# Attention weighing in 64x64 tiles, staggered by halves, with three score buffers in a ring

## What was changed

All matmuls of attention become 64x64. The weighing of a group is split in two halves of four matmuls, each over one half of the keys for the values and the other half for the denominators; the second half of a group is issued after the scores of the next iteration. The scores have three PSUM buffers, in a ring that also serves the q and k projections and the first two output projections. Both projections of a quarter are issued at its end. The exponentials have four buffers in SBUF instead of three.

```diff
-        if hp + 1 < NP and kt == 2 * qd + 1:
-            at.setdefault(gg, []).append(len(order))
-            order.append(("k", hp + 1, qd))
         if hp + 1 < NP and last_of_quarter(gg):
-            at.setdefault(gg, []).append(len(order))
-            order.append(("q", hp + 1, qd))
+            at.setdefault(gg, []).extend([len(order), len(order) + 1])
+            order.extend([("k", hp + 1, qd), ("q", hp + 1, qd)])
...
+def ring_slots():
+    slot, before, last = {}, {}, {}
+    def take(item, allowed):
+        k = min(allowed, key=lambda i: last.get(i, (-1, None))[0])
+        slot[item], before[item] = k, last.get(k, (-1, None))[1]
+        last[k] = (len(slot), item)
+    for gg in range(NG + LAG + 1):
+        w = gg - LAG - 1
+        if gg < NG:
+            take(("scores", gg), (0, 1, 2) if w < FIRST_PROJ else (0, 1))
+        for n in SMALL_AT.get(w, []):
+            take(("small", n), (0, 1, 2))
+        if w in (FIRST_PROJ, SECOND_PROJ):
+            take(("proj", (FIRST_PROJ, SECOND_PROJ).index(w)), (2,))
+    return slot, before
...
-            ps_s = [psum(m, f"ps_s{i}", [128, 2, 512]) for i in range(2)]
+            ring = [psum(m, f"ring{i}", [128, 2, 512]) for i in range(3)]
...
-            def weigh_values(gg):
...
-                E.wait_ge(a_exp, gg + 1)
...
-                for s in range(2):
-                    E.matmul(ps_o[64 * s:64 * s + 64, j:512], v_sb[:, hp, kt, 64 * s:64 * s + 64],
-                             p_sb[:, gg % 3, s, 0:n], start=first, stop=last)
-                for s in range(2):
-                    mm = E.matmul(ps_den[64 * s:64 * s + 64, j:512], ones_bf[:], p_sb[:, gg % 3, s, 0:n],
-                                  start=first, stop=last)
+            def weigh_half(gg, crossed, opens, closes):
+                hp, qd, kt = GROUPS[gg]
+                n, j = columns(gg)
+                for r in range(2):
+                    rows = slice(64 * r, 64 * r + 64)
+                    for s in range(2):
+                        cols = slice(64 * s, 64 * s + 64)
+                        if (r == 0) != crossed:
+                            mm = E.matmul(ps_o[cols, j:512], v_sb[rows, hp, kt, cols], p_sb[rows, gg % 4, s, 0:n],
+                                          start=opens, stop=closes)
+                        else:
+                            mm = E.matmul(ps_den[cols, j:512], ones_bf[rows, :], p_sb[rows, gg % 4, s, 0:n],
+                                          start=opens, stop=closes)
+                return mm
+            def first_half(gg):
...
+                E.wait_ge(a_exp, gg + 1)
...
+                weigh_half(gg, gg % 2 == 1, first_of_quarter(gg), False).then_inc(t_hf, 1)
+            def second_half(gg):
+                E.wait_ge(t_hf, gg + 1)
+                weigh_half(gg, gg % 2 == 0, False, last_of_quarter(gg)).then_inc(t_pv, 1)
...
-            for gg in range(NG + LAG):
+            for gg in range(NG + LAG + 1):
+                w = gg - LAG
                 if gg < NG:
-                    scores(gg)
-                if gg >= LAG:
-                    weigh_values(gg - LAG)
...
+                    dots(gg)
+                    biases(gg)
+                if w >= 1:
+                    second_half(w - 1)
+                    for n in SMALL_AT.get(w - 1, []):
+                        small(n)
+                    if w - 1 == FIRST_PROJ:
...
+                if 0 <= w < NG:
+                    first_half(w)
```

More of the change, by code:

```diff
@@ L123 @@
 SMALL, SMALL_AT = small_uses()
+def ring_slots():
[13 more added lines that the diff above has]
+    return slot, before
+RING, RING_BEFORE = ring_slots()
 def small_done(hp, qd):
@@ L191, in build @@
         l_w2, p_w2 = sems("l_w2", 2), sem("p_w2")
+        t_hf = sem("t_hf")
         t_s, a_exp, t_pv, a_ln, a_rec, a_osb, p_o = (sem("t_s"), sem("a_exp"), sem("t_pv"), sem("a_ln"),
@@ L244, in build @@
         e4 = region(e3, [("v_sb", [128, NP, NT, 128], BF16, 2), ("k_sb", [128, 2, S], BF16, 2), ("w2", [128, 2, S + 64], BF16, 2)])
-        e5 = region(e4, [("p_sb", [128, 3, 2, 512], BF16, 2), ("osb", [128, 512], F32, 4),
+        e5 = region(e4, [("p_sb", [128, 4, 2, 512], BF16, 2), ("osb", [128, 512], F32, 4),
                          ("rec", [128, 512], F32, 4), ("wqk_bf", [128, 2, 2, 8, 128], BF16, 2), ("chunk", [128, 4, D], F32, 4),
-                         ("c1", [128, 2, D], BF16, 2), ("stage", [128, 4, D], F8, 1)])
+                         ("spare", [128, 512], F32, 4), ("stage", [128, 4, D], F8, 1)])
+        region(offset["osb"], [("c1", [128, 2, D], BF16, 2)])
         region(e4, [("xn_bf", [128, 2, D], BF16, 2), ("bv_bc", [128, D], F32, 4)])
@@ L260, in build @@
         region(offset["chunk"], [("wd_sb", [128, 4, 4, D], F8, 1)])
-        region(offset["c1"], [("ob", [128, D], F32, 4)])
-        region(offset["stage"], [("gq_tm", [128, 2, D], BF16, 2)])
+        region(offset["spare"], [("ob", [128, D], F32, 4), ("gq_tm1", [128, D], BF16, 2)])
+        region(offset["rec"], [("gq_tm0", [128, D], BF16, 2)])
         assert s1 <= last_pair and s2 <= offset["w2"] + 2 * (S + 64) and s3 <= offset["p_sb"]
@@ L279, in build @@
             "p_sb", "wqk_bf", "osb", "rec", "chunk", "c1", "stage", "xn_bf", "bv_bc"))
-        (wd_sb, xr, yb, x1a, x1b, x1c, xq_tm, xq_fm, gu, g_act, gq_tm, gq_fm, ob) = (place[n] for n in (
-            "wd_sb", "xr", "yb", "x1a", "x1b", "x1c", "xq_tm", "xq_fm", "gu", "g_act", "gq_tm", "gq_fm", "ob"))
+        (wd_sb, xr, yb, x1a, x1b, x1c, xq_tm, xq_fm, gu, g_act, gq_tm0, gq_tm1, gq_fm, ob) = (place[n] for n in (
+            "wd_sb", "xr", "yb", "x1a", "x1b", "x1c", "xq_tm", "xq_fm", "gu", "g_act", "gq_tm0", "gq_tm1", "gq_fm", "ob"))
         (g_bc, b_bc, pb_bc, yb_i, gu_i, chunk_more, chunk_q) = (place[n] for n in (
@@ L306, in build, with small_bank, proj_bank, slot_free @@
         NSMALL = len(SMALL)
+        def small_bank(n):
+            return ps_sm[n % 2][:] if n < 8 else ring[RING[("small", n)]][:, 0, :]
+        def proj_bank(t, fh):
+            return ring[RING[("proj", t)]][:, fh, :] if t < 2 else ps_pj[fh][:]
+        def slot_free(E, item):
+            before = RING_BEFORE[item]
+            if before is None:
+                E.wait_ge(v_v, NT)
+                E.wait_ge(a_xtr, NT)
+            elif before[0] == "scores":
+                E.wait_ge(a_exp, before[1] + 1)
+            elif before[0] == "small":
+                E.wait_ge(a_sm, before[1] + 1)
+            else:
+                E.wait_ge(v_y, 2 * before[1] + 2)
         def held(u):
@@ L398, in transpose_gu @@
                     E.wait_ge(t_wd, 8 * (t - 1) + 2 * j + 2)
-                E.dma_start(out=gq_fm[:, 8 * j:8 * j + 8, :], in_=gq_tm[:, j % 2, :], transpose=True).then_inc(l_gt[j], 16)
+                E.dma_start(out=gq_fm[:, 8 * j:8 * j + 8, :], in_=(gq_tm0, gq_tm1)[j % 2][:], transpose=True).then_inc(l_gt[j], 16)
             load_x(1)
@@ L596, in small @@
                 kind, a, f = SMALL[n]
-                if n >= 2:
+                if n >= 8:
+                    slot_free(E, ("small", n))
+                elif n >= 2:
                     E.wait_ge(a_sm, n - 1)
@@ L600, in small @@
                     E.wait_ge(v_wsum, a + 1)
-                    E.matmul(ps_sm[n % 2][:, 0:1], ones_f[:], wsum[:, a:a + 1], start=True, stop=True).then_inc(t_sm, 1)
+                    E.matmul(small_bank(n)[:, 0:1], ones_f[:], wsum[:, a:a + 1], start=True, stop=True).then_inc(t_sm, 1)
                     return
@@ L606, in small @@
                 for kc in range(8):
-                    mm = E.matmul(ps_sm[n % 2][:], wqk_bf[:, a % 2, "qk".index(kind), kc, :],
+                    mm = E.matmul(small_bank(n), wqk_bf[:, a % 2, "qk".index(kind), kc, :],
                                   xn_fm[:, kc, f * 512:(f + 1) * 512], start=(kc == 0), stop=(kc == 7))
@@ L621, in tensor_program, with dots @@
                 values(t)
-            def scores(gg):
+            def dots(gg):
                 hp, qd, kt = GROUPS[gg]
@@ L627, in scores @@
                 q0 = qd * 512 + j
[L628 to L632, removed]
+                slot_free(E, ("scores", gg))
                 if first_of_quarter(gg):
@@ L639, in scores, with biases @@
                     for c in range(2):
-                        E.matmul(ps_s[gg % 2][64 * c:64 * c + 64, s, 0:n],
+                        E.matmul(ring[RING[("scores", gg)]][64 * c:64 * c + 64, s, 0:n],
                                  k_sb[64 * s:64 * s + 64, hp % 2, kt * 128 + 64 * c:kt * 128 + 64 * c + 64],
                                  oT[64 * s:64 * s + 64, hp, q0:q0 + n], start=True, stop=False)
+            def biases(gg):
+                hp, qd, kt = GROUPS[gg]
+                n, j = columns(gg)
+                b0 = qd * 512 + j - kt * 128
                 for s in range(2):
                     for c in range(2):
-                        mm = E.matmul(ps_s[gg % 2][64 * c:64 * c + 64, s, 0:n], j_bf[64 * s:64 * s + 64, :],
```

(73 more changed lines are left out.)

## What the kernel has to compute

```python
qkv = x @ W_w.T + W_b
q, k, v = jnp.split(qkv, 3, axis=-1)          # (b, 16, 2048, 64) each
attn = einsum('bhqd,bhkd->bhqk', q, k) / sqrt(d)
attn = where(causal, -inf, attn) + bias[None]  # bias from rpb by relative position
o = einsum('bhqk,bhkd->bhqd', softmax(attn), v)
y = layernorm(x + o @ proj_w.T + proj_b) * ln_g + ln_b
x = x + layernorm(y)
# feed-forward: weights clip(round(w / mean|w|), -1, 1), activations rounded to 8 bits per row
x = x + layernorm(bitlinear(silu(bitlinear(x, w_gate)) * bitlinear(x, w_up), w_down))
```

## The kernel as it stood

| | |
|---|---|
| median of 3 runs | 1291.83 us |
| the profiled execution, its time | 1291.01 us |
| its span, slowest core | 1289.4 us |
| spans of the 8 cores | 1281.2 to 1289.4 us |
| TensorE matmul busy | 1225.6 us, 95% |
| VectorE busy | 744.0 us, 58% |
| ScalarE busy | 603.8 us, 47% |
| GpSimd busy | 233.1 us, 18% |
| chain that ended last | PE 88%, DMA 5%, DVE 3%, ACT 2% |
| exponential, line 1112 | 320 times, 280.0 us busy |
| 200 to 300 us | PE 99.60, ACT 81.07 us busy, DMA share 0.99 |
| 400 to 480 us | PE 79.61, ACT 65.51 us busy, DMA share 0.90 |
| granted TensorE clock | 0.993 on the slowest core |

### Profiler output for the unedited kernel

The page is one execution under the profiler, slowest core; times in us unless marked ns, Lnnn a source line. Parts: engine busy times, 40 slices in busy tenths (PEclk is TensorE's granted clock), DMA queues, the critical chain, the costliest instruction groups (busy, mean ns, idle before and its releaser), DMA issues.

```text
span 1289.4 us, 23945 instructions; the slowest of 8 cores (1281.2 to 1289.4 us)
## 1 busy us (share of the span) xinstructions
PE 1225.6 (95%) x8070; PEld 498.5 (39%) x8070; DVE 744.0 (58%) x1138; ACT 603.8 (47%) x775; POOL 233.1 (18%) x354
## 2 busy tenths in 40 slices
PE   1899999999999999999999999999999999999985
PEld 0443332333333332344444444444444444444432
DVE  3565557596465641756557557656755775666531
ACT  1463878788788788832332331333133123313320
POOL 4331010111112111211202211220221122122101
PEclk9999999999999999999999999999999999999998
DMA  9999999997889894433574656557565655756464
GB/s 198 276 308 190 294 290 339 284 318 224 233 261 262 283 268 154 127 91 82 141 183 126 143 143 160 127 147 179 132 140 139 171 119 147 176 134 143 117 167 127
DMA packets 202967, 243.14 MB, mean 189 GB/s; under 512 B 92496, under 2 KB 166352, under 8 KB 202848
## 3 DMA queue, kind: packets, MB, share of 16 engines
q1 hardware_dynamic: 196272, 222.41, 62.1%
q0 software_dynamic: 5520, 14.99, 6.8%
q10 hardware_dynamic: 1056, 4.19, 1.0%
HBM read 212.38 MB, written 16.91 MB: 178 GB/s over the span
## 4 chain that ended last, share of the span: by engine, by line
PE 88%; DMA 5%; DVE 3%; ACT 2%; issue 1%; SPq 0%; POOL 0%; DVEq 0%; ACTq 0%; POOLq 0%
PE ps_g L707 16%; PE ps_u L710 16%; PE ps_dn L739 16%; PE ps_sm L607 9%; PE ps_s L640 8%; PE ps_o L663 7%; PE ps_den L666 5%; PE ps_s L645 5%; DMA x_sb<-x 4%; PE ps_pj L675 4%; PE ps_v L591 2%; DMA wd_sb<-wd_q 1%; ACT gu_i L1166 1%; PE ps_last L739 1%; DVE gu L921 0%
## 5 line engine op out<-in xcount | busy, mean ns | idle before, releaser
L1112 ACT ACTIVATE p_sb<-ps_s 128x1024 bf16<-128x1024 f32 (+1 forms) x320 | 280.0, 901 | 48.8 <-PE ps_s L645 38.8
L707 PE MATMUL ps_g<-wg_sb,xq_fm 128*128 128x512 fp8e4 x1024 | 241.9, 379 | 2.3 <-DVE gu L921 2.2
L710 PE MATMUL ps_u<-wu_sb,xq_fm 128*128 128x512 fp8e4 x1024 | 241.9, 379 | 0.0
L1160 ACT ACTIVATE g_act<-ps_g,rsg 128x512 bf16<-128x512 f32 x128 | 87.0, 681 | 298.2 <-PE ps_u L710 297.3
L739 PE MATMUL ps_dn<-wd_sb,gq_fm 128*128 128x512 fp8e4 x960 | 221.9, 379 | 1.3 <-ACT ob L1177 1.3
L921 DVE TENSOR_TENSOR gu<-g_act,ps_u 128x512 f32<-128x512 bf16 x128 | 87.5, 684 | 207.3 <-ACT g_act L1160 206.9
L707 PEld LDWEIGHTS ps_g<-wg_sb,xq_fm 128*128 128x128 bf16 x1024 | 99.7, 98 | 124.0 <-issue 5.4
L710 PEld LDWEIGHTS ps_u<-wu_sb,xq_fm 128*128 128x128 bf16 x1024 | 100.2, 98 | 120.8
L739 PEld LDWEIGHTS ps_dn<-wd_sb,gq_fm 128*128 128x128 bf16 x960 | 93.9, 98 | 114.7 <-issue 1.7
L640 PE MATMUL ps_s<-oT,k_sb 64*64 64x512 bf16 (+3 forms) x1280 | 121.1, 367 | 4.7 <-ACT p_sb L1112 1.7
L607 PE MATMUL ps_sm<-xn_fm,wqk_bf 128*128 128x512 bf16 x512 | 122.5, 384 | 0.0
(11 more groups left out here) (127 smaller groups left out, 1184.3 us busy)
## 6 DMA issues: line engine op xcount, KB each, us to landing
wd_sb<-wd_q SPq DMA_DIRECT2D x126, 512.0 KB, 5.0
chunk<-wuT SPq DMA_DIRECT2D x44, 512.0 KB, 6.0
chunk<-wdT SPq DMA_DIRECT2D x40, 512.0 KB, 5.7
chunk<-wgT SPq DMA_DIRECT2D x32, 512.0 KB, 11.6
chunk_more<-wdT SPq DMA_DIRECT2D x24, 512.0 KB, 19.1
chunk_more<-wuT SPq DMA_DIRECT2D x20, 512.0 KB, 21.4
x_sb<-x SPq DMA_DIRECT2D x16, 512.0 KB, 13.6
chunk_q<-wgT SPq DMA_DIRECT2D x16, 512.0 KB, 15.8
```

The source lines that it names most:

```text
L707: E.matmul(ps_g[k % 2][:], xq_fm[:, t % 2, kc, :], wg_sb[:, kc, k * 512:(k + 1) * 512], start=(kc == 0), stop=(kc == 7))
L710: mm = E.matmul(ps_u[k % 2][:], xq_fm[:, t % 2, kc, :], wu_sb[:, kc, k * 512:(k + 1) * 512], start=(kc == 0), stop=(kc == 7))
L1112: E.activation(p_sb[:, gg % 3, :, 0:n], ps_s[gg % 2][:, :, 0:n], AF.Exp, scale=1.0).then_inc(a_exp, 1)
L1160: E.activation(g_act[:, k % 2, :], ps_g[k % 2][:], AF.Silu, scale=rsg[:, t:t + 1]).then_inc(a_silu, 1)
```

## Expected

TensorE was taken to bound the kernel in attention; of 45 us saved there, VectorE's work would let about 31 us through, less possible load delay, taken as about 27 us: 1291.8 - 27 = 1265 us, range 1253 to 1279 us.

## Measured

The edit saved 1.1% of the run time.

The changed kernel takes 1278.2 us against 1291.96 us before it on the same chip: a ratio of 0.9889, with a 95% interval from 0.9876 to 0.9903. It is faster by about 14 us. The forecast was 1265 us in a range of 1253 to 1279 us.

What follows compares the result with a forecast made beforehand.

Steps and rivals of the forecast that it cites:

- changes of tile shape: Attention, full groups: switching between 64x64 scores and 128x64 weighing costs an excess of 0.07 us each; all-64x64 removes both switches.
- 640 changes of shape at 0.07 us: Attention: two switches of tile shape saved in each of 320 groups, 45 us in all, not all reaching the end.
- ScalarE, which I expected to just keep pace: Attention: full exponential 1030 ns, overlapping its neighbours a little, against 0.96 us per group; three score buffers help.
- TensorE would hardly idle in attention: Attention, from about 133 to 550 us: TensorE bounds the kernel, hardly idles, and the chain of waits lies on it.
- cap the gain at about 31 us: Before feed-forward: VectorE must quantize the first row block, starting 28.5 us earlier; first products follow some 3 us sooner besides.
- the earlier load of the up weights: Before feed-forward: the 4 MB load moves into the last weight units' time and may delay them by up to 8 us.
- near 474 us: End of attention: the first projection would be ready then, so VectorE, done with weight units at 487.9 us, starts at once.
- 27 us net: Whole kernel: the gain taken after VectorE's limit of about 31 us and a possible load delay of up to 8 us.
- The rival: Attention: 0.07 us excess is semaphore waits, which stay; added waits cost 0.02 us per group; 1298 us; chance of slower 0.03.

## Afterwards

### Why the prediction was right in direction and range, and where its sum was wrong

**That changes of tile shape cost time, and that an all-64x64 stage saves it: right.** With the ring, the staggered order and the added waits all kept, but the weighing put back on 128x64 tiles, the kernel took 1291.8 us, the same as before the change (1291.2 us beside it). That the time goes at the changes, and not to the 128x64 shape as such, is read from where the longer distances stand; no run had 128x64 tiles alone. The Trainium skill, in "TensorEngine Tiling (Array Packing)", section "Key Properties", says that a change of tiling mode drains TensorE; the traces agree in that each of the two changes in a full group costs about 0.12 us (1.11 against 0.87 us per group).

**The size, 640 changes of shape at 0.07 us or 45 us: the price was too low.** I took the 0.24 us between two sets of the same shape as the floor. It held part of the change's cost: with no change of shape left, sets follow each other every 0.21 us. With the weight stream made light, the attention stage shrank from about 433 to 379 to 384 us, some 51 us. That the sum comes near is partly luck: the 144 groups per core whose matmuls are all 512 columns wide saved 0.245 us each, 35 us; what is left for the 176 others, with narrower matmuls or a projection, is some 16 us or 0.09 us each, by an estimate from these numbers. ScalarE, which I expected to just keep pace, did: in that run TensorE waited 3.1 us for exponentials.

**That TensorE would hardly idle in attention, as before: wrong, and this is the step that failed.** The sum had no term for the larger number of instructions. The main cause of the small gain is that TensorE's instructions arrived late. Sixteen matmuls per group instead of twelve, in less time, need a 16 KB block of instructions every 8.5 us instead of every 11.5, and the blocks come over DMA engines that the weight stream and the kernel's other transfers keep 92% busy. TensorE then stopped in the middle of its work for 0.9 to 5.6 us at a time, about 28 us per core in all, and each of these 113 stops ended 0.9 to 1.7 us after an instruction block had landed. With the weight loads cut to a sixteenth and TensorE's program unchanged, its waits without a visible cause fell from about 27 to 2.4 us on the slowest core and the kernel took 1239.3 us instead of 1278.2. The same cut in the kernel before gave 1288.9 us, against 1291.2 with full loads. And splitting the weighing of the kernel before into sixteen matmuls per group, with its shapes and order kept, brought such stops there too, 35 on the eight cores where there had been 2, and made it 11 us slower, 1302.3 us. The Trainium skill, in "Runtime: NRT & Kernel Launch", section "Instruction fetch mechanics", says that instructions are fetched in 16 KiB blocks over a DMA queue of their own and that the cost of a block's boundary is mostly hidden. The traces agree on the blocks; hidden the cost is at 11.5 us per block or with free queues, and not at 8.5 us with full ones.

**The clock: not foreseen.** Some of the longer stops were followed by a spell of 3.4 us or more at 1.2 GHz. On the slowest profiled core of the changed kernel it was 27.3 us of the stage, in which TensorE does half the work, so up to 13.7 us more by an estimate. With the light weight stream no core had more than 6.8 us of it. It is an effect of the stops, not of the denser matmuls.

**That VectorE's work ahead of the feed-forward stage would cap the gain at about 31 us, and that the earlier load of the up weights might take up to 8 us of that: it did not come to either.** VectorE ended its weight units at 483.95 us and then waited 17.56 us for TensorE's first projection. I had put that near 474 us; it came at 504.9. The load of the up weights started at 494.3 us, after those units, so no run shows the 8 us. The cap is real all the same, and the run with the light weight loads lifted it with the stops, as VectorE's units ended at 370.5 us there. An estimate for the changed kernel with full loads and no stops: VectorE's units end at 483.95, its two preparing steps take 2.1, its chain 24.1 less a wait of 1.0, the transposing DMA 3.2, so the first gate matmul could start at about 512 us instead of 535.75. Of the 39 us between the two runs at most some 23 are the price of the stops in the kernel as it is; that was not run.

**The number.** The forecast of 27 us net against the 14 us measured looks like a mere error of size, and the time, 1278.2 us, lies at the very edge of the range. That it lies inside is luck: a saving that was put too low met a loss that I had not seen, and a cap that never acted stood in for part of it.

**The rival, that the longer distances between sets belong to the semaphore waits and would stay: wrong.** With the weighing back on 128x64 tiles the waits stand at the same places as in the changed kernel, and only the shape decided between 0.87 and 1.11 us per group.

What stays open: the packets themselves take about 0.95 us (median) in the kernel before and after alike, so a late block starts late rather than moving slowly. At the stops it starts from 2.5 us before to 3.2 us after the last matmul ahead of the stop. Whether it queues behind the weight stream's packets or is asked for late, the trace doesn't show. That the stops go with both, more instructions per time and full queues, is shown: on the eight cores 113 of them are there with both, 6 with the queues freed, 2 in the kernel before and none with the weighing back on 128x64 tiles.

### What to carry to other kernels

When a change gives an engine more and smaller instructions in less time, count its instructions per microsecond as one counts bytes, and look at how full the DMA engines are in that stage: waits put down to "issue", just after packets of the instruction queue, are the sign that it is starved of its program. Group matmuls by tile shape, and read what a change of shape costs from a stretch that has none. Before crediting a reordering or a further buffer that came with a change, put the old operation back alone inside it. And when an experiment frees a shared resource, ask what else it freed: here light loads removed the stops and VectorE's limit at once.

### What was unexpected of the hardware

- Four 64x64 matmuls of 512 columns follow each other every 0.21 us when all neighbours have that shape, and every 0.24 us just after a change of shape.
- An instruction block of 16 KB took about 0.95 us to move (median), and TensorE went on 0.9 to 1.7 us after it had landed; the stops lasted up to 5.6 us. The 113 stops fell away to 6 when the DMA engines were busy for 0.28 of the time instead of 0.92.
- The cores fare unequally: the same program lost 25.3 us in stops on one core and 39.6 us on another, and 6.8 to 34.1 us ran at half clock, so in the attention stage the slowest core of each kernel, which sets the time, went from 433.7 to 420.4 us, and the core with the shortest stage from 431.5 to 402.2.
- Freeing the DMA engines gave the kernel before 2.3 us and the changed kernel 39 us, though both stream the same bytes.
